# A graph layer on one core: the order of VectorE's and ScalarE's work within a chunk, and seven gathered columns fetched row by row instead of five

**Profile.** The page is one execution under the profiler, slowest core; times in us unless marked ns, Lnnn a source line. Parts: engine busy times, 40 slices in busy tenths (PEclk is TensorE's granted clock), DMA queues, the critical chain, the costliest instruction groups (busy, mean ns, idle before and its releaser), DMA issues.

```text
span 910.0 us, 27255 instructions
## 1 busy us (share of the span) xinstructions
PE 848.2 (93%) x7462; PEld 759.3 (83%) x7462; DVE 600.6 (66%) x2556; ACT 229.5 (25%) x505; POOL 678.4 (75%) x709
## 2 busy tenths in 40 slices
PE   1499999999999999999999999999999999998754
PEld 1388988899888888988988889888998889997753
DVE  6956676766776676767667667676677667675322
ACT  1312222122222222212312122221222222222221
POOL 7777777777777777777777777777777777777772
PEclk9799999999999999999999999999999999999775
DMA  9333333333333343333433333333333343333221
GB/s 215 88 77 93 81 95 90 89 99 82 96 95 81 95 98 82 96 83 94 98 83 96 98 82 95 80 97 99 80 97 86 93 98 81 95 96 81 53 43 21
DMA packets 84916, 81.54 MB, mean 90 GB/s; under 512 B 60918, under 2 KB 60918, under 8 KB 84760
## 3 DMA queue, kind: packets, MB, share of 16 engines
q0 software_dynamic: 22432, 34.46, 18.1%
q1 hardware_dynamic: 47028, 39.73, 15.6%
q10 hardware_dynamic: 15300, 5.56, 2.6%
HBM read 77.28 MB, written 2.40 MB: 88 GB/s over the span
## 4 chain that ended last, share of the span: by engine, by line
PE 77%; POOL 10%; issue 5%; DVE 5%; ACTq 1%; DMA 1%; ACT 0%; DVEq 0%; POOLq 0%
PE side_ps L865 38%; PE ep L843 16%; PE win_ps L875 12%; POOL x_src L387 10%; PE tp L830 8%; PE node_ps L884 1%; PE node_ps L891 1%; ACTq L469 1%; PE win_ps L851 1%; DVE left L561 1%; DVE left L557 1%; DMA x_rows<-in_x 1%; DVE pieces L559 0%; DVE hots L613 0%; DVE pieces L563 0%
## 5 line engine op out<-in xcount | busy, mean ns | idle before, releaser
L387 POOL DMA_INDIRECT x_src<-in_x,src_idx x701 | 677.7, 967 | 214.7 <-issue 210.1
L865 PE MATMUL side_ps<-pieces,hots 128*128 128x288 bf16 (+1 forms) x3234 | 428.0, 287 | 0.3 <-DVE hots L613 0.3
L865 PEld LDWEIGHTS side_ps<-pieces,hots 128*128 128x128 bf16 (+1 forms) x3234 | 316.9, 98 | 74.5 <-DVE hots L613 0.5
L613 DVE TENSOR_SCALAR hots<-side_off 128x256 bf16<-128x256 int16 (+1 forms) x1617 | 257.9, 247 | 26.8 <-PE side_ps L865 24.6
L428 ACT ACTIVATE attr_t<-tp 96x512 f32<-96x512 f32 x196 | 105.5, 587 | 487.1 <-PE tp L830 287.6
L843 PE MATMUL ep<-w_edge_t,attr_t 97*128 97x96 f32 x1564 | 194.3, 278 | 18.6 <-DVE msg L646 17.8
L843 PEld LDWEIGHTS ep<-w_edge_t,attr_t 97*128 97x128 f32 x1564 | 187.1, 195 | 25.6 <-issue 19.3
L875 PE MATMUL win_ps<-onehot,msg 128*96 128x96 f32 x1564 | 155.4, 255 | 2.7 <-ACT msg L437 2.7
L875 PEld LDWEIGHTS win_ps<-onehot,msg 128*96 128x96 f32 x1564 | 150.7, 171 | 5.2 <-ACT msg L437 2.9
L682 DVE TENSOR_TENSOR sums_t<-sums_t,win_ps 96x96 f32 x98 | 24.6, 251 | 192.4 <-PE win_ps L875 188.7
L646 DVE TENSOR_TENSOR msg<-ep,x_src 128x384 f32<-128x384 f32 x196 | 99.1, 539 | 23.9 <-DMA x_src<-in_x,src_idx 19.9
(11 more groups left out here) (61 smaller groups left out, 202.5 us busy)
## 6 DMA issues: line engine op xcount, KB each, us to landing
attr<-in_edge_attr SPq DMA_DIRECT2D x97, 384.0 KB
x_row<-in_x SPq DMA_DIRECT2D x1280, 0.4 KB
x_src<-in_x,src_idx POOLq DMA_INDIRECT x701, 2.4
x_act<-in_x ACTq DMA_DIRECT2D x640, 0.4 KB
x_rows<-in_x ACTq DMA_DIRECT2D x4, 576.0 KB, 9.8
out<-y ACTq DMA_DIRECT2D x48, 48.0 KB
src_idx<-in_src SPq DMA_DIRECT2D x97, 4.0 KB
dst_idx<-in_dst SPq DMA_DIRECT2D x97, 4.0 KB
```

The lines of the kernel that those rows point to most:

```text
L387: nc.gpsimd.indirect_dma_start(out=x_src[0:pc, s, k, :], out_offset=None, in_=x, in_offset=bass.IndirectOffsetOnAxis(ap=src_idx[s][0:pc, k ...
L613: nc.vector.tensor_scalar(hots[0:at, b, :, :], side_off[i % 2][0:at, :, :], float(P * b), None, ALU.is_equal).then_inc(hot_made, 1)
L865: last = nc.tensor.matmul(side_ps[:, c, 0:PIECES * F], hots[0:at, b, c, :], pieces[0:at, b, :, :], start=(b == 0), stop=(b == XT))
```

**Timings so far.**

| what | us |
|---|---|
| time, median of three runs (lowest, highest) | 915.3 (913.68, 918.29) |
| the profiled execution's own time | 911.93 |
| its span | 910.0 |
| TensorE busy | 848.2 (93%) |
| GpSimd busy, 701 gathers | 678.4 (75%) |
| VectorE busy | 600.6 (66%) |
| of that `hots`, 1617 instructions | 257.9 |
| ScalarE busy | 229.5 (25%) |
| TensorE busy from 300 to 600 us | 299.46 |
| TensorE busy from 850 to 880 us | 18.94 |

**Reference program.**

```python
ea = edge_attr @ W_edge.T + b_edge            # 100000 x 96
msg = relu(x[src] + ea)
aggr = segment_sum(msg, dst, num_segments=6250)
h = (1.0 + eps) * x + aggr
h = relu(h @ W1.T + b1)
out = layernorm(x + (h @ W2.T + b2))          # 6250 x 96
```

**Change tried.** VectorE takes the one-hot of the nodes ahead of everything else in a chunk, and makes both groups of `hots` for the next chunk in this one, ahead of the norm; before, one of the two groups stood behind the norm and the other was made in its own chunk. ScalarE fetches seven columns by rows instead of five: 32 rows ahead of the loop, then ten in each chunk instead of eight, and their numbers are read 16 at a time instead of eight. The last chunk's relus stand ahead of a root, and the other branch of ScalarE's program, which doesn't run here, stands first.

```diff
-ACT_TILES = 5
-ACT_ROWS = 8
+ACT_TILES = 7
+ACT_FIRST = 32
+ACT_EACH = 10
...
 # ScalarE
+            rows = []
+            def load_rows(low, high):
+                for e in range(low, min(high, ACT_TILES * P)):
+                    q, p = e // P, e % P
...
+                    if p % ROWS_READ == 0:
+                        _, rows[:] = nc.values_load_multi_w_load_instructions(
+                            act_src[0:1, q, p:p + ROWS_READ], engines=[mybir.EngineType.Activation],
...
+                    act.dma_start(x_act[q % 2][p:p + 1, :], x[bass.ds(rows[p % ROWS_READ], 1), :]
+                                  ).then_inc(act_loaded[q % 2], 16)
...
             def one_window(t):
...
                 if before is not None:
                     root(before)
-                if t >= 1:
+                if 1 <= t < CHUNKS:
                     relu_half(t - 1, 0)
                     relu_half(t - 1, 1)
                 if before is not None:
                     store(before)
-                load_rows(t)
+                load_rows(ACT_FIRST + t * ACT_EACH, ACT_FIRST + t * ACT_EACH + ACT_EACH)
                 if j is not None:
                     hidden(j)
+                if t == LAST:
+                    relu_half(t, 0)
+                    relu_half(t, 1)
                 if t >= LAST:
                     root(j)
                     store(j)
...
+            load_rows(0, ACT_FIRST)
             act.wait_ge(bias_loaded[2], 16)
             act.wait_ge(check_ready, CHECKS)
             spread = act.value_load(spread_i[0:1, 0:1], min_val=0, max_val=2 * CHUNKS)
-            with act.If(spread == 0):
+            with act.If(spread != 0):
                 for t in range(CHUNKS + 1):
-                    one_window(t)
+                    all_windows(t)
+                for j in range(TILES):
+                    node_pass(j)
...
             with act.Else():
                 for t in range(CHUNKS + 1):
-                    all_windows(t)
-                for j in range(TILES):
-                    node_pass(j)
+                    one_window(t)
...
 # VectorE
             make_hots(after_turn[0])
+            make_hots(after_project[0])
...
             def one_window(t):
...
-                if t in after_project:
-                    make_hots(after_project[t])
                 if t < CHUNKS:
                     take_dst(t, chunk_base[:, t:t + 1], dst_rel[t % 2])
                     if t >= 2:
                         dve.wait_ge(window_summed, t - 1)
                     dve.wait_ge(dst_taken, t + 1)
                     make_onehot(t, t % 2)
+                if begun is not None:
+                    offset_side(begun)
+                if t + 1 in after_turn:
+                    make_hots(after_turn[t + 1])
+                if t + 1 in after_project:
+                    make_hots(after_project[t + 1])
                 if before is not None and t < CHUNKS:
                     norm(before)
                 if begun_at(t + 1) is not None:
                     take_side(begun_at(t + 1))
-                if begun is not None:
-                    offset_side(begun)
-                if t + 1 in after_turn:
-                    make_hots(after_turn[t + 1])
```

More of the change, by code:

```diff
@@ L90, in build_gnn @@
     for q in range(ACT_TILES):
-        c = P * (q + 1) // ACT_ROWS + 2
+        c = (P * (q + 1) - ACT_FIRST) // ACT_EACH + 2
         while c in pair_of or c in row_tile_of:
@@ L95, in build_gnn @@
     act_tile_of = {t: q for q, t in enumerate(act_rowed)}
-    assert len(act_tile_of) == ACT_TILES and max(act_rowed) < LAST and P % ACT_ROWS == 0
+    assert len(act_tile_of) == ACT_TILES and max(act_rowed) < LAST
     def shape_of(t):
@@ L413, in _ @@
             act.dma_start(b1_col[:], b1.rearrange("(f a) -> f a", a=1)).then_inc(bias_loaded[2], 16)
+            rows = []
+            def load_rows(low, high):
+                for e in range(low, min(high, ACT_TILES * P)):
+                    q, p = e // P, e % P
+                    if p == 0:
+                        act.wait_ge(act_src_loaded[q], 16)
+                        if q >= 2:
+                            act.wait_ge(added, 2 * act_rowed[q - 2] + 2)
+                    if p % ROWS_READ == 0:
+                        _, rows[:] = nc.values_load_multi_w_load_instructions(
+                            act_src[0:1, q, p:p + ROWS_READ], engines=[mybir.EngineType.Activation],
+                            min_val=0, max_val=N - 1,
+                            skip_runtime_bounds_check_because="every source is a row of x")
+                    act.dma_start(x_act[q % 2][p:p + 1, :], x[bass.ds(rows[p % ROWS_READ], 1), :]
+                                  ).then_inc(act_loaded[q % 2], 16)
             act.wait_ge(eps_ready, 1)
@@ L456, in store @@
                 act.dma_start(out[j * P:j * P + n, :], y[m][0:n, :]).then_inc(stored[m], 16)
[L458 to L470, removed]
             def one_window(t):
@@ L757, in all_windows @@
                     add_chunk(t, NB)
[L758 to L761, removed]
                 if t + 1 in pair_of:
```

**Forecast.** The prediction took TensorE to bound the middle and GpSimd's gathers the end. It summed 915 + 74 (stops) + 2 (early rows) - 20 (end waits) - 3 (relus) = 968 us, took 958 as likeliest, and gave 910 to 980.

**After the run.** Run time went up by 8.3%.

| | before | after |
|---|---|---|
| time, median (lowest, highest), us | 914.79 (913.68, 918.29) | 993.66 (987.28, 1002.38) |
| the profiled execution's own time | 911.93 | 994.52 |
| its span | 910.0 | 991.3 |
| TensorE busy | 848.2 | 885.0 |
| TensorE not busy (span less busy) | 61.8 | 106.3 |

The change makes the kernel slower: the ratio is 1.0832, 95% interval 1.0769 to 1.0895. The ratio leaves out the slowest of the four executions after, 1002.38 us. Of the 81.3 us that the span grew, 44.5 are time in which TensorE does nothing, and 36.8 are longer busy time for the same 7462 matmuls.

The account below looks back on a forecast made before the run.

Parts of the forecast that it names:

- TensorE bounds the middle, and the chain norm, store, rows, copy has no slack: Middle, 300 to 600 us: TensorE busy 299.46 of 300 us; every second chunk ScalarE's chain delays the projection if late.
- eight more instructions ahead of it: VectorE's norm, middle: the second group of hots, at 0.16 us an instruction, puts `y` back by 1.3 us.
- The two more rows that ScalarE issues in each chunk: ScalarE's chain, middle: 2 x 0.40 = 0.8 us, less the rarer reading of row numbers, about 0.6 on average.
- Some 41 stops of TensorE of 1.8 us, 74 us: Chunks through 86: some 41 carry a norm, and TensorE stands still some 1.8 us in each, 74 us lost.
- The 32 rows ahead of the loop: Before the loop: 13 us of issuing, partly hidden, add about 2 us.
- TensorE's own waits for the gathers at the end: End: a late TensorE catches up with the gathers; 17.8 us before the projections, near 20 with the rest, given back.
- The last relus: End: they can follow the hidden layer's at 895.1 instead of starting at 897.75, giving back 2.6 us.
- the sum: Whole kernel: 915 + 74 + 2 - 20 - 3 = 968 us, from stops, early rows, end waits and relus.
- 958 instead of the sum's 968: Whole kernel: 958 us taken as likeliest, since a chunk without a read of row numbers may stall less.
- Two gathers: GpSimd, end: two columns fewer at 1.27 us each, 2.5 us; not counted again once the gathers end no chain.

**Why the prediction was wrong.**

The main cause of the measured outcome is that VectorE's norm was put behind both groups of hots. That makes ScalarE late with `attr_t`, TensorE stands still before its projection in nearly every second chunk, and it then also runs slower. With the norm moved ahead of both groups and nothing else touched, the kernel took 901.1 us instead of 993.7, and TensorE's wait for `attr_t` fell from 62.2 to 1.3 us.

ScalarE's longer row work makes this cause dear. With VectorE's order of before and all of ScalarE's change the kernel took 919.0 us, so VectorE's change costs 75 us beside ScalarE's; with VectorE's change alone it took 936.9 us, so it costs 22 us without ScalarE's.

The prediction said 958 us with a range to 980; the kernel took 993.66. Point by point:

- **TensorE bounds the middle, and the chain norm, store, rows, copy has no slack.** Right. `y` ended 3.47 us after the variance before (645.36 to 648.83 us) and 4.72 us after it in the changed kernel (656.59 to 661.31), 1.25 us later; eight more instructions ahead of it were to put it back by 1.3.
- **The two more rows that ScalarE issues in each chunk cost about 0.6 us on average.** Right, but it is a mix. From the start of the store to the end of the rows the kernel before, which reads eight row numbers in each chunk, takes 4.54 us (648.87 to 653.41). The changed one takes 5.85 where a read of 16 row numbers falls among its ten rows (640.54 to 646.39) and 4.57 where none does (200.28 to 204.85). So the stop is of two kinds: of the 36 waits while rows are issued (60 to 910 us), 19 are 1.9 to 2.8 us and 17 at most 1.34.
- **Some 41 stops of TensorE of 1.8 us, 74 us.** There were 36 of 1.7 us, 61.0 us, and 62.2 with four small ones at the end. The term was 12 us too high, most of it because TensorE did not stop in five of the chunks, and this hid a part of what was missing elsewhere. The 32 rows ahead of the loop, put at 2 us, cost one wait of 3.9.
- **TensorE's own waits for the gathers at the end shrink, which gives back near 20 us.** Right: the 17.8 us that the projections of the kernel before waited for gathered rows shrank to 0.5.
- **The last relus, which now stand ahead of a root, give back 2.6 us.** Right. From the start of the hidden layer's relu in the last chunk but one to the last store, 9.75 us before (894.76 to 904.51) became 6.62 (981.85 to 988.47), while in the kernel with the norm moved it was 7.15 (889.22 to 896.37), 2.6 us less than before. The 0.5 us between the two fit TensorE's clock, 1.00 there up to 986.1 us and 0.50 with the norm moved.
- **The step that failed: the sum priced the stops only as time standing still.** TensorE's speed afterwards was put at nothing. The trace of the kernel before showed this price already: from 850 to 880 us, where TensorE waited for gathers and was busy for 18.94 of 30 us, the granted clock was 0.83 (the last three numbers of the row are the clock, the DMA share and GB/s). In the changed kernel the same 7462 matmuls took 885.0 us instead of 848.2, which is 36.8 us. With the measured terms, 910.0 + 62.2 + 3.9 - 17.3 + 36.8 less about 5 for the end (2.6 for the relus and 2.7 from the last store on) is 990.6, against a span of 991.3.

```profile
850.00:880.00 30.00, 18.94 (x140) 18.02 (x139) 10.74 (x29) 8.87 (x19) 22.69 (x25) 0.83 0.21 44
```

- **The second step that failed: 958 instead of the sum's 968.** The 10 us were taken off because chunks in which ScalarE reads no row numbers might stall less. That was already in the average of 0.6.

Most of the 36.8 us is the clock. TensorE was busy at the lower of its two levels for 89.4 us, against 32.9 before; one `side_ps` instruction took 0.255 us there and 0.133 at full clock, so half of the difference, about 28 us, is an estimate of what the clock cost. The other 8 or 9 us come with the waits as well: VectorE's part alone had 35 waits for `attr_t` and less busy time at the lower level than the kernel before (25.5 us), and its busy time was still 2.2 us longer. What they are stays open.

That the clock is a cost beside the waits, and not another name for them, was shown by filling the waits. With 9 extra matmuls ahead of each long wait and 3 ahead of each short one, 59.9 us of work, the granted clock rose from 0.947 to 0.983 and the time fell from 993.7 to 965.6 us. TensorE was then busy for 903.3 us, so its own work took 843.4 us instead of 885.0, and only 18.7 us of its busy time fell on the lower level. A uniform 6 matmuls, 60.5 us, left waits of up to 1.6 us and gave 990.8 us at a clock of 0.963.

Busy time is also the larger part of why the parts do not add up. The span grew by 23.3 us with VectorE's part alone, by 7.4 with ScalarE's part alone and by 81.3 with both; of the surplus of 50.6 us, 32.5 are busy time. VectorE's part alone gave 37.3 us of waits, none over 1.6 us, and 936.9 us; ScalarE's part alone gave 22.5 us of waits after the start, none over 1.6 us, and 919.0 us. In both, TensorE's busy time stayed at 850 us, against 848.2 before. In the whole change the delays come one on top of the other in the same chunks: 62.2 us of waits, the longest 2.8. Nineteen of them are 1.9 us or more. The granted clock fell to half within 2.1 us of the end of 14 of these 19, of 2 of the 17 shorter ones in the same stretch (1.09 and 1.20 us), and nowhere else between 60 us and the last 6 us; with VectorE's part alone it fell so, within 2.2 us, after 5 of the 32 waits of 0.9 to 1.6 us. So a longer wait is far more often followed by the lower clock than a short one. The rest of the surplus is idle time, 18.1 us: the delay of either part alone was taken up in part by TensorE's waits for gathers at the end, 17.8 us in the kernel before and 1.0 us or less with either part, and they can be used up only once.

The Trainium skill says in "TensorE: Matmul & The Clock Gate", section "HAM oscillation — how this bites in real kernels", that waits between groups of matmuls can drop the array to half clock, so that each following group starts slowly and this is paid again in every round of the loop. This case's trace agrees that a wait is followed by half clock, with 0.69 and 0.60 behind a wait of 2.44 us; it was paid after 16 of the 36 waits and not in every round.

**What to carry to other kernels.**

When an engine is full, look at what its operands' producer does in the same stretch before work is moved on any other engine: here a norm of VectorE behind 2.5 us of other work made the kernel 993.7 us, and the same norm ahead of that work 901.1. Price a repeated stop of TensorE twice, once as idle time and once by the granted clock after it, and don't add up separately measured parts where their delays fall into the same stop. Short results that another engine waits for (here a norm of 128 rows, 0.5 us) belong ahead of long work that is needed only in the next round.

**What the runs showed of the hardware.**

- Doing more was faster. About 60 us of useless matmuls in TensorE's waits made the changed kernel 28 us faster, with its granted clock at 0.983 instead of 0.947. Nearly the same amount of them, spread evenly, gave 3 us.
- TensorE's granted clock fell to half after 14 of 19 waits of 1.9 to 2.8 us, after 2 of 17 of 0.4 to 1.34 us in the same kernel, and after 5 of 32 waits of 0.9 to 1.6 us in the kernel with VectorE's part alone.
- The time from the last store's issue to the end of the span was 5.5 and 5.8 us in the two kernels without ScalarE's part of the change (before: 904.51 to 910.0; VectorE's part alone: 927.54 to 933.3), and 2.8 to 3.0 us in the five with it (988.47 to 991.3 in the changed kernel, 896.37 to 899.2 with the norm moved, 914.62 to 917.4 with ScalarE's part alone, 985.11 to 987.9 and 959.78 to 962.8 with the added matmuls). So it belongs to ScalarE's part. In that part the branch that runs stands last instead of first; whether this gives the 2.7 us, or another edit of ScalarE's program, no run separates.
- The kernel with the norm moved ends 10.8 us before the kernel before (899.2 against 910.0). Two gathers are 2.5, the relus 2.6 and the end 2.7. The remaining 3 us lie in GpSimd's other 699 gathers, which took 0.960 us each instead of 0.967 and waited 1.1 us more in all; their cause stays open.
